# Casts of found positions from VectorE to ScalarE, with six position buffers

**Profiler page.** How to read it: one execution, slowest core, us unless ns; L and a number is a source line. 1 busy time by engine, 2 the same in 40 slices (tenths; PEclk the granted TensorE clock), 3 DMA queues, 4 the chain that set the end, 5 groups by cost and what they waited for, 6 DMA issues and landing times. The chain is left out here.

```text
span 1787.6 us, 23847 instructions
## 1 busy us (share of the span) xinstructions
PE 1449.3 (81%) x6990; PEld 806.1 (45%) x7073; DVE 1328.6 (74%) x2954; ACT 969.3 (54%) x1454; POOL 397.4 (22%) x316
## 2 busy tenths in 40 slices
PE   1693899999997957788788887887887888888874
PEld 1472466666654733334334434443443444344442
DVE  4588644444443778798898898888888888888875
ACT  1571233323324633667667666666667667576665
POOL 1000000000000100032332333323323323232346
PEclk9796899999998989999999999999999999999986
DMA  6110000000000000000000000000000000000000
GB/s 169 36 53 7 1 1 0 0 0 0 0 0 1 0 1 1 1 1 6 1 6 7 1 7 7 1 7 7 1 6 6 1 7 3 4 7 1 6 6 13
DMA packets 27419, 17.11 MB, mean 10 GB/s; under 512 B 3242, under 2 KB 25018, under 8 KB 27322
## 3 DMA queue, kind: packets, MB, share of 16 engines
q1 hardware_dynamic: 25210, 11.75, 2.4%
q10 hardware_dynamic: 2112, 4.19, 0.9%
HBM read 11.74 MB, written 4.19 MB: 9 GB/s over the span
## 5 line engine op out<-in xcount | busy, mean ns | idle before, releaser
L1288 PE MATMUL ps<-WP,work 128*128 128x512 bf16 x2221 | 578.2, 386 | 79.6 <-DVE work L1603 61.9
L1288 PEld LDWEIGHTS ps<-WP,work 128*128 128x128 bf16 x2304 | 209.8, 99 | 373.6 <-issue 116.8
L819 ACT ACTIVATE work<-ps,c,sc 128x512 f32<-128x512 f32 x128 | 99.7, 779 | 246.5 <-PE ps L775 246.4
L844 DVE SCALAR_TENSOR_TENSOR work<-ps,nc,WB 128x512 f32<-128x512 f32 x128 | 95.9, 750 | 154.7 <-PE ps L780 151.9
L1603 DVE SCALAR_TENSOR_TENSOR EX<-ps,work,EX 128x512 f32<-128x512 f32 x224 | 167.0, 746 | 57.1 <-PE ps L1288 48.3
L1603 DVE SCALAR_TENSOR_TENSOR M<-ps,work,M 128x512 f32<-128x512 f32 x224 | 167.0, 746 | 52.2 <-PE ps L1288 43.7
L1603 DVE SCALAR_TENSOR_TENSOR work<-ps,work 128x512 f32<-128x512 f32 x240 | 178.3, 743 | 16.9 <-ACT work L1443 6.5
L1234 POOL TENSOR_TENSOR work<-work 128x512 f32<-128x512 f32 x64 | 82.5, 1289 | 438.0 <-DVE work L1616 438.0
L1429 ACT ACTIVATE work<-ps,work 128x1024 bf16<-128x1024 bf16 x96 | 106.7, 1111 | 104.5 <-PE ps L1268 104.5
L787 PEld LDWEIGHTS ps<-Wo,work 128*128 128x128 f32 x1024 | 132.9, 191 | 60.8 <-issue 45.9
L1472 ACT ACTIVATE EX<-EX,HO,HW 128x512 f32<-128x512 f32 x192 | 144.2, 799 | 0.0
(11 more groups left out here) (298 smaller groups left out, 2251.2 us busy)
## 6 DMA issues: line engine op xcount, KB each, us to landing
work<-in_adj_dram SPq DMA_DIRECT2D x16, 256.0 KB, 2.8
out_dram<-work SPq DMA_DIRECT2D x16, 256.0 KB, 2.3
W<-in_L_ffn_W_dram SPq DMA_DIRECT2D x2, 512.0 KB
Wo<-in_L_ffn_Wo_dram SPq DMA_DIRECT2D x1, 512.0 KB
WtS<-in_L_ffn_Wt_dram SPq DMA_DIRECT2D x1, 256.0 KB
Wc<-in_L_ffn_Wc_dram SPq DMA_DIRECT2D x1, 256.0 KB
Wg<-in_L_ffn_Wg_dram SPq DMA_DIRECT2D x1, 256.0 KB
Wd<-in_L_ffn_Wd_dram SPq DMA_DIRECT2D x1, 256.0 KB
```

What stands on the lines that cost most here:

```text
L819: act.activation(h1[e % 2], PS[1 + e % 2][:, :], ACT.Relu, bias=c1[:, e:e + 1], scale=sc1[:, e:e + 1]).then_inc(h1_ready, 1)
L844: dve.scalar_tensor_tensor(h2[e % 2].rearrange("p (t n) -> p t n", n=P), PS[3 + e % 2][:, :].rearrange("p (t n) -> p t n", n=P), nc2[:, e: ...
L1288: last = pe.matmul(PS[u % CB4][:, :], OHT[q % 2][:, k * P:(k + 1) * P], WP[:, part, :], start=(part == 0), stop=(part == 2))
```

**Starting point.**

| what | before |
|---|---|
| time, median of 3 | 1786.52 us (1785.63 to 1788.94) |
| the profiled execution: its own time | 1789.56 us |
| the profiled execution: span | 1787.6 us |
| PE busy | 1449.3 us (81%) |
| DVE busy | 1328.6 us (74%) |
| ACT busy | 969.3 us (54%) |
| POOL busy | 397.4 us (22%) |
| stretch 1190 to 1490 us: PE, DVE, ACT, POOL busy | 246.95, 264.02, 197.79, 97.99 us |

**Task.**

```python
def _L1_ffn_ref(x, ...):
    xf = x.reshape(T, D)                        # T = 8192 tokens, D = 128
    t = max over d of (xf[:, None, :] + Wt[None, :, :]) + bt      # 512 outputs f
    z = t[:, :, None]
    cvx = jnp.max(z * sl_cvx[None] + of_cvx[None], axis=-1)
    ccv = jnp.min(z * sl_ccv[None] + of_ccv[None], axis=-1)
    trop = s * cvx + (1.0 - s) * ccv
    classical = jax.nn.gelu(xf @ Wc + bc, approximate=False)
    g = jax.nn.sigmoid(xf @ Wg + bg)
    return (g * trop + (1.0 - g) * classical) @ Wd + bd
```

**Change tried.** The cast of eight positions from uint32 to bfloat16 leaves DVE. DVE now writes each set of positions into one of six buffers and raises `index_found` with an instruction of its own after the drain that ends the search; ACT waits for it and does the cast with a copy, at a place fixed in its order, and raises `index_ready`. DVE waits for the cast of six batches earlier before it writes a buffer again. With the cast gone a T selection on DVE has three parts in place of four, so its last part, another max, comes one candidate earlier.

```diff
--- before.py
+++ after.py
@@ -1127,7 +1127,7 @@
         rest = [carve(8 * G4) for _ in range(2)]
         resto = carve(8 * NG)
         taken = carve(2 * NG)
-        index = carve(8).bitcast(U32)
+        index = [carve(8).bitcast(U32) for _ in range(ROUNDS)]
         idxb = [carve(4).bitcast(BF16) for _ in range(ROUNDS)]
         padded = carve(4).bitcast(BF16)
         opened = padded[:, G4 - 1:2 * G4 - 1]
@@ -1161,6 +1161,7 @@
         out_summed, out_made, out_stored = sem("out_summed"), sem("out_made"), sem("out_stored")
         ones_made, index_ready, oh_turned, oh_differed, oht_ready = (
             sem("ones_made"), sem("index_ready"), sem("oh_turned"), sem("oh_differed"), sem("oht_ready"))
+        index_found = sem("index_found")
         cand_summed, cand_used, first_ready = sem("cand_summed"), sem("cand_used"), sem("first_ready")
         min_ready, open_ready, slotm_ready = sem("min_ready"), sem("open_ready"), sem("slotm_ready")
         bm_filled, bm_read = sem("bm_filled"), sem("bm_read")
@@ -1430,6 +1431,16 @@
                     act.wait_ge(oh_differed, q + 1)
                     act.activation(OHT[q % 2], OHD, ACT.Relu, bias=ones[:, 0:1], scale=-1.0).then_inc(oht_ready, 1)
 
+                def hand_index(b):
+
+                    if b not in NUMBER:
+                        return
+                    n = HANDED[b]
+                    act.wait_ge(index_found, n + 1)
+                    if n >= ROUNDS:
+                        act.wait_ge(oh_turned, NUMBER[HAND[n - ROUNDS]] + 1)
+                    act.copy(idxb[n % ROUNDS], index[n % ROUNDS]).then_inc(index_ready, 1)
+
                 def first(b):
 
                     if b not in NUMBER:
@@ -1502,9 +1513,13 @@
                     if slots:
                         act.wait_ge(bm_filled, (g - 1) * FILLS + F_SLOTT + 1)
                         act.copy(slotT, BM[:, :]).then_inc(bm_read, 1)
-                    lines(1, 0, 4)
+                    lines(1, 0, 3)
+                    if slots:
+                        hand_index(("S", g - 1, 0))
+                    lines(1, 3, 4)
                     if slots:
                         onehots(("S", g - 1, 0))
+                        hand_index(("S", g - 1, 1))
                     else:
                         onehots(("T", g, 2))
                     lines(1, 4, ENTRIES)
@@ -1519,14 +1534,18 @@
                     else:
                         onehots(("T", g, 3))
                     lines(2, 3, ENTRIES)
+                    hand_index(("T", g + 1, 0))
                     functions(2)
                     if slots:
                         onehots(("T", g, 3))
                     lines(3, 0, 3)
                     first(("T", g, 3))
                     onehots(("T", g + 1, 0))
+                    hand_index(("T", g + 1, 1))
                     lines(3, 3, ENTRIES)
+                    hand_index(("T", g + 1, 2))
                     functions(3)
+                    hand_index(("T", g + 1, 3))
                     if slots:
                         act.wait_ge(bm_filled, (g - 1) * FILLS + F_XT + 1)
                         wait(act, fn_summed[0], (g - 1) * NC)
@@ -1544,6 +1563,8 @@
                 act.wait_ge(ones_made, 5)
                 normalised(0)
                 normalised(1)
+                for j in range(G4):
+                    hand_index(("T", 0, j))
                 onehots(("T", 0, 0))
                 first(("T", 0, 0))
                 for g in range(NG + 2):
@@ -1557,21 +1578,17 @@
                     dve.drain()
                     dve.max(dst, src)
 
-                def locate8(src, dst):
-
+                def locate8(src, dst, b):
+
+                    n = HANDED[b]
+                    wait(dve, index_ready, n - ROUNDS + 1)
                     dve.drain()
-                    dve.max_index(index, dst, src)
+                    dve.max_index(index[n % ROUNDS], dst, src)
                     dve.match_replace(src, dst, src, FAR)
                     dve.drain()
-
-                def hand_index(b):
-
-                    n = HANDED[b]
-                    if n >= ROUNDS:
-                        dve.wait_ge(oh_turned, NUMBER[HAND[n - ROUNDS]] + 1)
-                    dve.tensor_copy(idxb[n % ROUNDS], index).then_inc(index_ready, 1)
-
-                SELECT_PARTS = 4
+                    dve.sem_inc(index_found, 1)
+
+                SELECT_PARTS = 3
 
                 def select(g, j, part):
 
@@ -1582,10 +1599,8 @@
                         dve.wait_ge(y_made, g + 1)
                         find8(y, top[g % 2][j])
                     elif part == 1:
-                        locate8(y, top[g % 2][j])
+                        locate8(y, top[g % 2][j], ("T", g, j))
                     elif part == 2:
-                        hand_index(("T", g, j))
-                    else:
                         dve.max(rest[g % 2][:, 8 * j:8 * j + 8], y)
 
                 def maximum(b, k):
@@ -1645,8 +1660,7 @@
                     if r == 0:
                         dve.wait_ge(bm_read, h * FILLS + F_ROWS + 1)
                     find8(YO[:, 0:P], topo[:, 8 * r:8 * r + 8])
-                    locate8(YO[:, 0:P], topo[:, 8 * r:8 * r + 8])
-                    hand_index(("S", h, r))
+                    locate8(YO[:, 0:P], topo[:, 8 * r:8 * r + 8], ("S", h, r))
                     if r == 1:
                         dve.max(resto[:, 8 * h:8 * h + 8], YO[:, 0:P])
 
```

**After the run.** The kernel now needs 1.0% less time.

| | before | after |
|---|---|---|
| time, median | 1786.38 us (1785.63 to 1788.94, 4 runs) | 1769.49 us (1769.40 to 1769.81, 4 runs) |
| after / before | | 0.990, 95% interval 0.9888 to 0.9913 |
| the profiled execution: its own time, span | 1789.56, 1787.6 us | 1769.44, 1767.5 us |
| DVE busy | 1328.6 us | 1297.7 us |
| ACT busy | 969.3 us | 981.2 us |

The account below looks back on a forecast made before the run. DVE was taken to set the last layer's pace. About 36 us of casts off it, less 5 us for increments, left 31 us; three quarters, 24 us, gave 1762 us, range 1746 to 1777 us in 8 of 10 cases.

Parts of the forecast that it names:

- The step that was mis-sized: DVE's last layer: 36 us of casts leave, 5 us for increments return; three quarters of 31 us gives 24 us saved.
- The term that was left out: ACT's start: the forecast gave it no cost, saying T casts lie far behind the search that they need.
- The S0 hand-over: S0 cast to PE's transposes: they start some 0.8 us earlier, after standing 2.79 us and leaving DVE idle 1.78 us.
- The way to the other side: ACT stands still at S casts, handing work on late; 1 us per group beyond the gain: about 1802 us; slower 0.07.

**Why the prediction was right in kind and high in size.**

**What the change saves.** The prediction said that DVE sets the pace in the last layer and that a cast which meets POOL waits for it, so that taking the casts off DVE shortens the kernel. That holds. The kernel went from 1786.38 to 1769.49 us, and DVE's busy time fell by 30.9 us. The main cause is the wait for POOL. Of the six casts in a group, two are long. One is that of S0, the first of the two batches for tokens that need 16 more positions: 1.13 to 1.14 us in nine of 16 groups, beside the tensor_tensor in which POOL makes the next group's candidates. The other is that of T2, the group's third tile: 0.90 to 0.93 us in 13 groups, beside another tensor_tensor of POOL. The others take 0.16 to 0.35 us, but for one of 0.94 us. In before the instructions behind the 96 casts start 31.0 us after the casts in sum, and 20.2 us of that lie at these 22.

For S0 the cause is shown by a run: with every cast left on DVE, and only POOL's candidates moved some 4 us ahead, the S0 cast took 0.17 us and the kernel 1776.26 us, the same as with the two S casts alone moved to ACT (1776.11 us). For T2 it is argued and not shown. With only the T casts moved the shortest group is 0.81 us shorter, and a T2 cast ended with POOL's tensor_tensor each time; but no run took POOL out of T2's way alone, or kept the max that now comes one candidate earlier at its old place.

The Trainium skill says of this, in "SBUF — State Buffer", section "Who interferes with whom", that DVE and GpSimd (POOL here) share a pair of ports as an exclusive lock, that a copy or cast can need it, and that a tensor_tensor with both inputs in SBUF contends with GpSimd's reads. The traces agree as far as the waits go: the copy took up to 1.139 us, and a tensor_tensor in its place up to 1.137 us, with no gain in time (1787.48 us beside 1787.93 us for before). That the ports are the reason no run here shows.

**The step that was mis-sized.** The sum was 36 us off DVE, less 5 us for increments, and three quarters of the 31 us that remain. That is 23 us; the prediction wrote 24, and its 1762 us lie 24.5 us below before. The casts' durations do sum to 36.4 us in the trace. But DVE's next instruction starts up to 0.09 us before a cast is recorded as done, so that the order of DVE could win the 31.0 us between starts and not 36. The increments cost 96 x 0.04, some 4 us, near the 5 us set aside. What was left gave 1.77 us in the shortest group (67.59 to 65.82 us; a group is measured from one group's merges on DVE to the next's) and 23.7 us over 14 groups as they ran. So the loop delivered what was forecast for the whole. That is partly luck: 31 us were too much, 27 remained, and three quarters was too small a share, 23.7 of 27 came through.

**The term that was left out** is the start. The prediction said that ACT's T casts lie far behind the search that they need. In ACT's first lines they don't: all four casts stand ahead of the first one-hots, ACT waits 1.27 us for each of three more searches, and the first candidate comes 3.0 us later than in before (7.25 us behind the first cast in place of 4.21). With only the first cast ahead of the one-hots it came 3.2 us earlier again, and the kernel took 1766.39 us. The end cost another 1.1 us: from the last but one group's merges to the end of the span 101.4 us in place of 100.3. In the profiled executions 23.7 us saved between the merges of the first and the fifteenth group, less 2.5 us until those merges and 1.1 us behind, make the 20.1 us by which the spans differ. The median of before is 3 us below its profiled execution, and that leaves 16.9.

**The S0 hand-over** was to start PE's transposes some 0.8 us earlier and to cut DVE's idle time of 1.78 us behind them. PE's wait fell by 0.95 us, from 2.79 to 1.84 us. But the 1.78 us were only partly the cast: in groups in which PE's granted clock stayed at 1.00 DVE idled 0.74 us there, with the same long cast, and it idles 0.71 us in the kernel after. The other microsecond was PE working at a clock near 0.5. That fall is gone from S0, but falls turn up early in T0 of other groups, and the time by which twelve groups lie above the shortest is the same, 9.5 and 9.4 us. So the clock explains none of the gain here. It does explain why the halves don't add up in time: with the T casts alone moved the S0 cast still stood behind POOL, the clock fell behind it in eleven of these twelve groups, that sum rose to 17.3 us, and the kernel took 1785.79 us.

**The way to the other side**, ACT standing still at the S casts, didn't come: from 1200 to 1700 us ACT waits 5.7 us for DVE's searches, but its wait for PE's transposes is 14.5 us shorter.

**What to carry to other kernels.**

A small instruction with a median of 0.17 us and a mean of 0.38 us, like the 96 casts of before, is waiting for something in some places: look at which other engine's instruction ends with it, and ask whether moving that one is cheaper than moving the small one. Price an instruction in a full order by the start of the next one, not by its own duration, and look at the first iteration by itself when work goes to another engine's fixed order. Where groups repeat, compare the shortest group of each kernel before comparing times: groups with a lower granted clock were up to 3.2 us longer, and with the T casts alone moved that hid a saving of 0.81 us a group.

**What the runs showed of the hardware that was not expected.**

A tensor_tensor of 128x8 with both inputs in SBUF waited for POOL just like the copy: 154 to 1137 ns beside 158 to 1139 ns. An increment of its own behind a drain moved DVE's next instruction by 0.04 us; raised by max_index instead it came 0.28 us earlier at ACT, and the kernel took 1759.08 us in place of 1769.49 us. And PE's granted clock fell to 0.50 (1.2 of 2.4 GHz) behind an idle time of 2.79 us in six groups of before, but not in three others with the same idle time: at S0 the eight transposes took 1.01 us there and 0.61 us elsewhere.
